# An attention and feed-forward kernel on 8 cores: unread products in the last head pair, a smaller barrier, and another order of loads behind it

## The diff under test

In the last pair every unit gets one more product of 128 x 512 (`filler`) into a bank that nothing reads any more. Behind attention, TensorE waits for the last exponential alone, and the other engines no longer wait for the last two steps of x1 (`v_epi`, `g_x1`). In SyncE's queue the loads of w1 for quads 3 and 4 come ahead of the reloads of x1, which wait for the store of x1 to end as before, and the four loads of w2 stand one by one between loads of w1 and no longer in a row behind quad 7's.

```diff
         def attention_over(e):
             e.wait_ge(t_pv, NU)
-            e.wait_ge(v_epi, 4 * NP)
-            e.wait_ge(g_x1, 4 * NP)
             e.wait_ge(a_exp, NU)
...
-            e.wait_ge(d_x1s[0], 16)
-            e.wait_ge(d_x1s[1], 16)
-            for st in (5, 6, 7):
-                load_x1t(st)
-            load_x1g(0)
-            load_x1g(1)
-            x1_spilled(e)
             for G in range(NGRP + 2):
                 for b in range(8):
                     q = 8 * G + b + 2
...
-                    if G == 0 and b == 5:
+                    if G == 0 and b == 2:
+                        e.wait_ge(d_x1s[1], 16)
+                        for st in (5, 6, 7):
+                            load_x1t(st)
+                    if G == 0 and b == 3:
+                        x1_spilled(e)
+                        load_x1g(0)
+                        load_x1g(1)
+                    if 5 <= 8 * G + b <= 8:
 
                         e.wait_ge(a_xqf, 5)
-                        for q4 in range(4):
-                            e.dma_start(
-                                out=w2T[:, 8 * q4 * D:8 * (q4 + 1) * D],
-                                in_=t2scr[:, 8 * q4 * D:8 * (q4 + 1) * D]
-                            ).then_inc(d_w2, 16)
+                        q4 = 8 * G + b - 5
+                        e.dma_start(
+                            out=w2T[:, 8 * q4 * D:8 * (q4 + 1) * D],
+                            in_=t2scr[:, 8 * q4 * D:8 * (q4 + 1) * D]
+                        ).then_inc(d_w2, 16)
...
+            def filler(s):
+
+
+                if s == 0:
+                    e.wait_ge(v_q, 4 * NP)
+                    e.wait_ge(a_k, 4 * NP)
+                if s == 9:
+                    e.wait_ge(a_c, 2 * NP)
+                e.matmul((psQK, psN)[s >= 9][:], idbf[:], vaug[:, 0:512],
+                         start=True, stop=True, skip_group_check=True)
+
...
+                if hp == NP - 1:
+                    filler(s)
                 for u in units_valued_in(slot):
                     context(u)
...
-            attention_over(e)
+            e.wait_ge(a_exp, NU)
 
             def first(q):
```

## What the kernel has to compute

```python
x = x + attn(_layernorm(x), W_query, W_key, W_value)   # x: (8, 2048, 1024), 16 heads of 64, causal
x = x + ffn(_layernorm(x), w1, conv_w, conv_b, w2)

# ffn: both linear layers on 8-bit activations and ternary weights
h = bit_linear(x, w1)                 # 1024 -> 4096
h = depthwise_conv1d(h.transpose(0, 2, 1), conv_w, conv_b)   # 3 taps over the sequence
h = _silu(h.transpose(0, 2, 1))
return bit_linear(h, w2)              # 4096 -> 1024
```

## Where the time went without the edit

| what | value |
|---|---|
| median of 3 runs | 1076.68 us (1076.55 to 1076.76) |
| the profiled execution | 1078.64 us, span 1077.0 us (core 4; cores 1063.9 to 1077.0) |
| busy, share of the span | PE 84%, DVE 72%, ACT 66%, POOL 64% |
| last head pair, first score to last value product | about 456.9 to 513.3 us |
| first product of `first(0)`; of `first(3)`; of `first(8)` | 517.47; 540.28; 576.22 us |
| 470 to 475 us | PE busy 4.01 us, granted clock 0.50 |
| 485 to 490 us | PE busy 3.50 us, granted clock 1.00 |
| 16 value products in a row at 472.72 us; 8 in a row at 484.25 us | 1.06 us; 0.42 us |

### Profiler output for the unedited kernel

One profiled execution on the slowest core, in us unless ns is written; L12 is line 12 of the kernel. 1 busy time (PEld: TensorE's weight loads), 2 busy tenths in 40 slices (PEclk: granted clock), 3 DMA queues, 4 the chain that ended last, 5 costly groups with the idle time before them and its releaser, 6 DMA issues.

```text
span 1077.0 us, 23688 instructions; the slowest of 8 cores (1063.9 to 1077.0 us)
## 1 busy us (share of the span) xinstructions
PE 902.4 (84%) x7308; PEld 536.7 (50%) x7308; DVE 771.2 (72%) x1189; ACT 707.8 (66%) x1116; POOL 693.7 (64%) x912
## 2 busy tenths in 40 slices
PE   2999999997968787866574668999989899999898
PEld 1454454553434343533463555666656566666443
DVE  2687665656786877782566979898897989888631
ACT  3553898897757676869585766757577676766300
POOL 2221765757666768663453795959879597979590
PEclk9999999999889999968788789999999999999899
DMA  8933757676556566674545121433314233332112
GB/s 263 330 127 128 234 177 251 204 226 193 186 191 199 190 209 195 208 234 166 182 169 178 59 99 59 140 115 119 137 60 152 105 118 119 101 116 99 40 39 79
DMA packets 38747, 166.87 MB, mean 155 GB/s; under 512 B 4833, under 2 KB 4962, under 8 KB 29922
## 3 DMA queue, kind: packets, MB, share of 16 engines
q1 hardware_dynamic: 34210, 148.59, 42.7%
q0 software_dynamic: 4416, 16.78, 4.2%
HBM read 140.18 MB, written 25.17 MB: 154 GB/s over the span
## 4 chain that ended last, share of the span: by engine, by line
PE 42%; DVE 15%; issue 12%; POOL 10%; ACT 10%; DMA 8%; DVEq 1%; SPq 1%; ACTq 0%; POOLq 0%
PE psM L864 11%; PE psO L882 11%; PE psQK L693 6%; POOL hs L626 6%; PE psS L750 5%; ACT PT L1025 5%; PE psPV L769 4%; PE psV L668 3%; DVE hs L1407 3%; DVE t1s L1246 2%; DMA w1b<-t1scr 2%; DMA wqkst<-wqk 2%; ACT hs L1075 2%; DVE amx L1426 2%; DMA x1scr<-x 2%
## 5 line engine op out<-in xcount | busy, mean ns | idle before, releaser
L1025 ACT ACTIVATE PT<-psS,nbias 128x1024 bf16<-128x1024 f32 (+1 forms) x320 | 299.9, 988 | 83.3 <-PE psS L750 81.9
L864 PE MATMUL psM<-xqT,w1b 128*128 128x258 bf16 x2048 | 253.1, 285 | 50.1 <-DVE hs L1407 29.4
L617 POOL TENSOR_TENSOR hs<-hs,tb 128x256 f32<-128x256 f32 x256 | 200.0, 809 | 114.7 <-DVE hs L1407 114.2
L864 PEld LDWEIGHTS psM<-xqT,w1b 128*128 128x128 fp8e4 x2048 | 205.7, 102 | 98.8 <-issue 59.4
L1075 ACT ACTIVATE hs<-psM,convb_s,convw_s 128x256 f32<-128x256 f32 x256 | 146.4, 572 | 109.9 <-PE psM L864 103.5
L626 POOL TENSOR_TENSOR hs<-hs,srow 128x256 f32<-128x256 f32 x256 | 189.9, 773 | 11.2 <-ACT srow L1093 11.2
L769 PE MATMUL psPV<-vaug,PT 128*128 128x65 bf16 x2176 | 116.3, 200 | 18.9 <-DVE ctx L1224 10.8
L769 PEld LDWEIGHTS psPV<-vaug,PT 128*128 128x128 bf16 x2176 | 92.6, 101 | 79.0 <-issue 59.4
L693 PE MATMUL psQK<-ln1T,wqkb 128*128 128x512 bf16 x480 | 127.6, 391 | 3.4 <-DVE qkE L1165 1.4
L1407 DVE SCALAR_TENSOR_TENSOR hs<-psM,convw_s,hs 128x256 f32<-128x256 f32 x256 | 108.9, 475 | 28.4 <-ACT tb L1079 28.0
L1079 ACT ACTIVATE tb<-psM,convw_s 128x256 f32<-128x256 f32 x256 | 121.8, 476 | 0.0
(11 more groups left out here) (125 smaller groups left out, 1084.4 us busy)
## 6 DMA issues: line engine op xcount, KB each, us to landing
wbuf<-w1q SPq DMA_DIRECT2D x32, 1024.0 KB, 6.8
wbuf<-w2p SPq DMA_DIRECT2D x32, 1024.0 KB, 6.5
w1b<-t1scr SPq DMA_DIRECT2D x64, 512.0 KB, 3.7
x<-x SPq DMA_DIRECT2D x16, 512.0 KB, 15.4
wqkst<-wqk POOLq DMA_DIRECT2D x16, 512.0 KB, 7.9
x1scr<-x POOLq DMA_DIRECT2D x4, 2048.0 KB, 8.7
x1g<-x1scr SPq DMA_DIRECT2D x16, 512.0 KB, 4.3
out<-x1g SPq DMA_DIRECT2D x16, 512.0 KB, 2.6
```

The costliest lines, as they stand in the source:

```text
L617: e.tensor_tensor(hs_quad(q)[:, part], hs_quad(q)[:, part], tb_quad(q)[:, part], ALU.add).then_inc(g_add, 1)
L864: inst = e.matmul(psM[j][:, 0:GRP + 2], w1b[:, at:at + 128], xqT[:, x0:x0 + GRP + 2], start=(kc == 0), stop=(kc == 7))
L1025: e.activation(out=pt_unit(u).rearrange("p (h w) -> p h w", w=512)[:, :, 128 * j:512], in_=psS[u % 2][:].rearrange("p (h w) -> p h w", w=512)[
```

## Timing with the edit

Faster: a run takes 1.1% less time than it did.

The changed kernel takes 1065.51 us (median of four runs) against 1076.72 us before. In one of the four, 1088.25 us, the cores of one die had a lower granted clock; the ratio leaves it out and goes by the other three, 1062.71 to 1067.34 us: 0.9886, interval 0.9857 to 0.9915, or 12.3 us less. A second measurement gave 1062.97 us against 1075.08 us before, ratio 0.9889 (0.9874 to 0.9904). The profiled execution took 1062.71 us, span 1061.2 us on its slowest core, 3 (before: core 4).

The account below looks back on a forecast made before the run. It held that early in the feed-forward half TensorE isn't the limit but stands 20.7 us waiting for w1 and x1; 14 us from loads and barrier plus 2 from unread products take 1076.7 to about 1061 us, range 1052 to 1070.

Parts of the forecast that it names:

- The load for quad 3 would land in time beside the store: First w1 wait, feed-forward half: load issued when quad 0 is done, sharing DMA engines with x1's store; 7.8 us go.
- The load for quad 8 would take about 5 us behind 1 MB of w2: Second w1 wait, 8.8 us: load takes about 5 us instead of 16.02, with one and a half quads of lead.
- Only part of the stalls comes back: Quads 0 to 7: not all 20.7 us return, since ScalarE and VectorE caught up during stalls; loads give 9 to 11.
- ScalarE's 5.3 us a quad: Feed-forward quads: ScalarE needs 4 x (572 + 476) + 1065 ns each, so 42 us for eight.
- The estimate of 48 to 50 us for the first eight quads: Quads 0 to 7: some 47 us of ScalarE work with rounding and turning, 48 to 50 with hand-overs, against 58.7 before.
- The smaller barrier: Start of the feed-forward half: TensorE's 4.1 us wait for GpSimd's last additions to x1 goes, gaining 4 us.
- the two terms: Feed-forward half: 9 to 11 us from the loads and 4 from the barrier, 14 in all.
- The unread products: Last head pair: keeping TensorE awake saves a few tenths in perhaps ten units, counted as 2 us of gain.
- Its price for the low clock: Last pair: 16 value products took 1.06 us at clock 0.50 against 0.84 at the full clock.
- The sum: Whole kernel: 1076.7 - 14 - 2, about 1061 us; faster by over 0.2% given 0.94.
- The loads and the barrier were put at 14 us: Feed-forward half: loads 9 to 11 us plus barrier 4 us.

## Review

### Why the prediction was right, and where its terms were off

The main cause of the 12.3 us is the order in which SyncE issues its loads. With that order alone, on the kernel before, the time fell by 9.4 us (1067.7 us, ratio 0.9913). The load of w1 for the fourth quad (a quad is 512 of the hidden features, with its own 512 KB of w1) no longer stands behind the wait for the store of x1, and the load for the ninth no longer behind 4 MB of w2. The second half of this was measured by itself: with the four loads of w2 put back in a row, the changed kernel took 1070.8 us, 5.3 to 5.6 us more by the ratios.

1. *The load for quad 3 would land in time beside the store.* Right. It was issued at 518.11 us in place of 535.33 and landed 5.4 us later, and no wait for w1 is left. By the Trainium skill, DMA: Bandwidth & Descriptors, section "Queues, rings and completion order", a DMA engine takes turns between the queue rows for which it has work, and the store was on another queue than the loads. The traces agree: the load was served while the store ran, from 517.80 us for 14.0 us. That wasn't free for the store, which took 9.5 us where the first load was issued 6.4 us behind it, but no wait of TensorE for a load is left. Before, beside five reloads, the store took 18.2 us.

   *The load for quad 8 would take about 5 us behind 1 MB of w2.* Right: 5.2 us, where it took 16.0 us behind 4 MB.

2. *Only part of the stalls comes back, 9 to 11 us from the loads, since the other engines catch up in them.* Right, and 9.4 us was measured for the loads alone. The reason was told by ScalarE's 5.3 us a quad, and the trace after names VectorE. On the first 16 quads TensorE waited for VectorE's taps for 25.1 us in place of 18.1 (slowest core; 24.4 in place of 19.4 in the mean of the cores), longest before the fourth quad, 4.40 us. There ScalarE had ended its part of the third quad at 528.40 us, and VectorE began its taps only at 531.14, behind the norms of the next tokens. So of the fourth quad's 7.80 us only 3.4 came back. The estimate of 48 to 50 us for the first eight quads, which was made for the slowest core, was right by its size: 48.3 us there with the loads alone and 47.1 in the changed kernel (47.5 and 45.9 in the mean of the cores).

3. *The smaller barrier, at which TensorE no longer waits for GpSimd's last additions to x1, gives 4 us.* Right only together with the loads. Alone it gave nothing: 1077.1 us, ratio 1.0006. The first product came 4.0 us sooner, and the third quad, at whose end TensorE waits for w1, took 12.9 us in place of 9.9, since that load starts when the store of x1 has ended, whatever TensorE does. On top of the new order of loads the barrier is worth 3.6 us by the ratios (0.9913 without it, 0.9880 with it) and 3.5 us in the traces (608.1 against 604.6 us from the last pair's start to the end, mean of the cores). The prediction added the two terms and didn't say that one hangs on the other; with both parts in the change, the sum was still right.

4. *The unread products, one in each unit of the last head pair, hold TensorE's clock there and give 2 us.* This step failed: the saving inside the pair never came. The clock was held only in part. The granted clock of the pair rose from 0.70 to 0.81 (mean of the cores), but on core 3 it stayed at 0.50, the lower level of 1.2 GHz, from 465 to 475 us with the products as without. TensorE had stood 1.84 us just before the clock fell there and stood another 2.52 us while it was low, and an in-order engine issues no product while it waits. Where the clock was held it gave nothing back either: the pair got 0.7 to 1.0 us longer, not shorter, since it waits for ScalarE and VectorE, as the prediction itself had noted. Its price for the low clock was misread too, though in the other direction: it put 16 value products at 0.84 us at the full clock, twice the 0.42 us of a group of 8, while 16 in a row take 0.65 us at that clock in the kernel before (at 447.18 us). What the products gave came behind the pair: from 510 us on the clock was 1.00 and not 0.50, and the first two quads took 9.3 us in place of 11.1 to 11.4. The net is 1.5 to 1.7 us in the traces (603.1 and 602.9 against 604.6 us, mean of the cores), and in the kernel's time it can't be told from nothing: ratios 0.9886 and 0.9889 with the products, 0.9880 and 0.9903 without. That this lies near the forecast 2 us is luck. The Trainium skill, TensorE: Matmul & The Clock Gate, section "What's actually happening", has the clock at either half or full, lowered by idleness and raised by activity; the 0.50 and 1.00 here agree with this, and the figures between them are means over stretches in which the clock changed.

5. *The sum.* Forecast about 16 us, measured 12.3 by the ratio and 11.9 in the second measurement, both inside the stated range. The loads and the barrier were put at 14 us and gave 12.9 (0.9880, without the products) and 10.4 (0.9903) in two measurements. The baseline was probably part of the error: the prediction took the first eight quads' 58.7 us and the 16.6 us of waits for w1 from the slowest core of one execution, while the means over the cores were 54.6 and 9.7 us. The other cores had less to gain, and after the change one of them set the time. How much of the difference this makes isn't shown.

### What to carry to other kernels

A load that the next stage needs goes ahead of waits for stores and of bulk loads in an in-order queue; splitting a bulk load and putting it between the urgent ones was worth 5.3 to 5.6 us here without moving a byte less. Before counting a barrier's time, ask what ends the next wait: if that is a transfer timed by something else, the time gained is only waited for later, and the two changes must be made together. A profile of the slowest core can overstate a stall whose length differs by core (16.6 us there and 9.7 in the mean, here); take the mean over the cores, and see which engine's wait lies under the one that is removed. And a higher clock of an engine is worth time only in a stage that waits for this engine.

### What the runs showed of the hardware

Products that nothing reads stand still wherever TensorE stands: with one in each unit the granted clock was still 0.50 from 465 to 475 us, around waits of 1.84 and 2.52 us. Over the whole pair they raised it from 0.70 to 0.81, and the pair took 0.7 to 1.0 us more. The one gain was at the hand-over: TensorE entered the next stage at clock 1.00 in place of 0.50, and its first two quads took about 2 us less.

A 2 MB store to memory took 9.5 us when loads came beside it only after 6.4 us, 14.0 us with loads beside it from 0.3 us on, and 18.2 us with five reloads in its first 4 us. A load of 512 KB landed in 5.4 us beside the store, in 5.2 us behind 1 MB on its own queue and in 16.0 us behind 4 MB.
